# A gated cross-attention and product-key layer on eight cores: the first load in two pieces, the values' product ahead of the keys', and the second batch's attention tail moved up in the order of the feed-forward half

## The chip, the cores and the metric

One Trainium2 chip, all 8 cores in use. Each core runs the same program on its own 2 of 16 batches, with no traffic between cores. The metric is device time in microseconds (us) of the slowest core. The median of 3 runs of the kernel before is 97.38 us (97.3 to 98.46).

## What is computed

The reference, cut to what matters (T = 128 positions, 256 features, 32 query heads, 8 key heads of 8 features):

```python
# attention half
q = heads(concat([ctx, ln(x)]) @ Wq, 32)
k, v = heads(ln(x) @ Wk, 8), heads(ln(x) @ Wv, 8)
sk, sv = heads(ctx @ Wsk, 8), heads(ctx @ Wsv, 8)
scores = q @ [rep(sk), rep(k)]^T / sqrt(8) + alibi, masked to windows of 64 (ctx) and 32 (x)
x = x + tanh(g_xattn) * (softmax(scores) @ [rep(sv), rep(v)]) @ Wo
# feed-forward half: product keys, 4 heads, 8 picks a head out of 2048 experts
q1, q2 = split(ln(x) @ Wq_ffn)
s1, i1 = top_k(q1 @ keys1^T, 8);  s2, i2 = top_k(q2 @ keys2^T, 8)
best, pick = top_k(s1[:, None] + s2[None, :], 8);  idx = i1 * 128 + i2 at pick
h = silu(ln(x) . e_down[idx]) * relu(best)
x = x + tanh(g_ffn) * sum_k h_k * e_up[idx_k]
```

## The kernel before, in words

Each engine has its order of work written out by hand, and semaphores tie the orders together. The attention works in 4 parts, numbered `s` = 0 to 3: batch `b = s // 2`, and half `c = s % 2` of the heads. For each part TensorE first forms scores without a maximum (`max_scores(s)`, whose first 8 matmuls in `max_constants(s)` put mask and slopes into the bank), VectorE takes row maxima (`maxima(s)`), TensorE turns them (`turn_max(s)`), VectorE copies them (`max_copy(s)`), TensorE forms the scores again transposed with the maxima taken off (`scores(s)`), ScalarE takes the exponentials (`exps(s)`), TensorE multiplies with the values (`times_v(s)`), ScalarE copies (`o_copy(s)`), TensorE transposes (`outputs(s)`), VectorE normalises (`att_normalise(s)`). A batch closes with `transpose_o(b)`, two copies `o_t_copy`, `project_o(b)`, `att_residual(b)`, `ffn_stats(b)`, a power on GpSimd, `ffn_norm(b)`, `transpose_xn2(b)`.

The feed-forward half does not gather experts. TensorE computes all 2048 hidden values of a batch in 16 groups of 128 experts (`hidden(b, c, groups)`, 4 groups to a chunk `c`), ScalarE applies `silus`. Which experts count comes from a chain on VectorE: `top_halves`, `top_pairs`, `top_best`, `top_names`, `top_places` find places and weights, `first_hots` and `one_hots` write them as one-hot bf16 matrices in two halves, TensorE multiplies these into a dense coefficient matrix (`coefficients(b, halves)`, 96 small matmuls a half), VectorE multiplies it into the hidden values (`activations(b)`), and `up_project(b)` (16 groups, two matmul instructions each) ends the batch.

Loads are all issued by SyncE on one queue (helper `load`, L289). First `x`, then `first` (710 KB: the context transposed, the context's half of Wq, Wsk, Wk, and small constants with the identity matrix), then, once `x` has landed, `second` (385 KB: the other half of Wq, Wsv, Wv, gates), `c_bf` (640 KB: masks, positions, slopes, identity in bf16) and `wo`. After `wo` everything else is loaded one after another, each issued when the one before it has landed: iotas, keys, two pieces of Wq_ffn, 8 pieces of `down`, 8 pieces of `up`.

What sets the order around the change:

- `ctx_project_q` (L724) is TensorE's first real work and waits for all of `first`. `transpose_xn` needs the identity out of `first`, and `ctx_project_k` needs `wk_rep`, which VectorE spreads out of `first` (`spread_wk`, L476).
- `project_k(s)` with b = 1 waits for `k_ready >= s - 1`, since the bank it adds into is still being copied by `k_copy(s - 2)` on ScalarE. ScalarE's order is `k_copy(0)`, `k_copy(1)`, `v_copy(0)`, `k_copy(2)`, `k_copy(3)`.
- `max_constants(1)` waits for all four key copies and the value copy.
- `hidden(0, c)` for c of 2 and 3 waits for `o_normed >= 3`, `hidden(1, c)` for the silu of the same bank, `coefficients(0)` for both similarity copies of batch 1.
- `up_project(b)` waits for `act_ready`, which VectorE gives in two steps per batch, and for all of `up`.

TensorE's order before, from the attention of batch 0 on (all matmuls of the attention go through the helper `mm`, so that they show as L714):

Of the kernel before, what the change touches and what calls it, by code (L numbers as in the profile page):

```python
# [17 lines left out]
B = BATCHES // NCORES  # L18
# [33 lines left out]
NI1 = E // NK  # L52
NPICK = FH * FK
NG = T // 4
# [14 lines left out]
F_WK = F_WQ + KC * HID  # L69
# [18 lines left out]
def program(nc, x, first, second, wo, fwq, keys_t, down_t, up, c_bf, c_iota, out):  # L88
    st = ExitStack()
    with st:  # L90
# [6 lines left out]
        def sem(name):  # L97
            return st.enter_context(nc.semaphore(name))
# [104 lines left out]

        x_loaded = sem("x_loaded")
        first_loaded = sem("first_loaded")
        second_loaded = sem("second_loaded")
        cb_loaded = sem("cb_loaded")
        wo_loaded = sem("wo_loaded")
# [77 lines left out]
        @block.sync  # L286
        def _(sp):
            def load(dst, src, s):
                sp.dma_start(dst, src).then_inc(s, 16)  # L289

            load(x_all[:, :, :], x[:, :, :], x_loaded)
            load(first_sb[:, :], first[:, :], first_loaded)

            sp.wait_ge(x_loaded, 16)
            load(second_sb[:, :], second[:, :], second_loaded)
            load(cb[:, :], c_bf[:, :], cb_loaded)
            load(wo_sb[:, :, :], wo[:, :, :], wo_loaded)
# [12 lines left out]
            for i in range(PARTS):  # L310
                a = slice(NI1 // PARTS * i, NI1 // PARTS * (i + 1))
                load(up_sb[:, a, :], up.rearrange("(a p) n -> p a n", p=128)[:, a], up_loaded)
                sp.wait_ge(up_loaded, 16 * (i + 1))
            for b in range(B):
                sp.wait_ge(y_ready, b + 1)
                sp.dma_start(out[b, :, :], x_in[b][:, :]).then_inc(out_stored, 16)
            sp.wait_ge(out_stored, 16 * B)

        @block.gpsimd
        def _(pool):  # L320
# [13 lines left out]
            pool.memset(v_near[0:KB, :, 0, :, :], 0.0).then_inc(v_set, 1)  # L334
            pool.wait_ge(cb_loaded, 16)
            for s in range(NS):
# [11 lines left out]
        def _(act):  # L348
# [64 lines left out]
            xn_copy(1)  # L413
            k_copy(0)
            k_copy(1)
            v_copy(0)
            k_copy(2)
# [11 lines left out]
            sims_copy(0)  # L429
            exps(3, (0,))  # L430
            o_copy(2)
            exps(3, (1,))
            act.wait_ge(half_set, 1)
            nc.scalar.activation(silu_table[:, :], half_neg[:, :], ACT.Silu)
            o_copy(3)
            silus(0, (0, 1))
            o_t_copy(1, (0, 1))
            silus(0, (2, 3))
            xn2_copy(1)
            fq_copy(1)  # L440
            sims_copy(1)
            silus(1, range(4))

        @block.vector
        def _(dve):
# [137 lines left out]

            def top_names(b, ranked, turned):

# [4 lines left out]
                dve.wait_ge(dve_step, turned)  # L590
                first = mark(v.tensor_copy(w_parts[b][:, 0, :], picks_t[:, 2, :]))
                dve.wait_ge(dve_step, hot)
# [73 lines left out]
            spread_q(1)  # L666
            spread_q(2)
            maxima(0)
            spread_q(3)
            max_copy(0)  # L670
# [13 lines left out]
            best = top_halves(0)  # L684
            pairs = top_pairs(0, best)
            att_normalise(2)
            ranks_of = top_best(*pairs)
            att_normalise(3)
            names = top_names(0, *ranks_of)
            top_places(0, *names)  # L690
            att_residual(1)
            ffn_stats(1)
            first_hots(0)
            ffn_norm(1)
            one_hots(0)
# [3 lines left out]
            activations(0)  # L699
            names = top_names(1, *ranks_of)  # L700
            top_places(1, *names)
# [7 lines left out]
        def _(pe):  # L709
# [6 lines left out]
            def ctx_project_q():  # L716
                pe.wait_ge(first_loaded, 16)
                for c in range(NC):
                    for k in range(KC):
                        mm(q_ps[c], wq_sb[0][:, k, 128 * c:128 * c + 128], ctx_sb[:, :, k, :], start=(k == 0), stop=False)  # L720
# [65 lines left out]
            def max_scores(s, pieces=range(len(PIECES))):  # L786
                b, c = divmod(s, NC)
                rows = [slice(32 * g, 32 * g + 32) for g in range(NG4)]
                if 0 in pieces:
                    max_constants(s)  # L790
                for n, at, width, to in [PIECES[i] for i in pieces]:
                    for g, r in enumerate(rows):
                        last = mm(score_ps[s][:, g, to:to + width], q_own[r, b, c, n].rearrange("p j q -> p (j q)"), k_rep[r, b, c, at:at + width],
                                  start=False, stop=True)
                if len(PIECES) - 1 in pieces:
                    last.then_inc(max_filled, 1)

            def max_constants(s):
                b, c = divmod(s, NC)
                if s == 0:  # L800
                    pe.wait_ge(cb_loaded, 16)
                    pe.wait_ge(k_ready, 1)
# [15 lines left out]
            def turn_max(s):  # L818
                pe.wait_ge(max_split, s + 1)
                nc.tensor.transpose(score_ps[s][:, 0, 0:64].bitcast(BF16), m_cols[s][:, :], cb[:, B_IDENT:B_IDENT + 128]).then_inc(max_turned, 1)  # L820

# [129 lines left out]

            def coefficients(b, halves=range(2)):

                if b == 0 and 0 in halves:
                    pe.wait_ge(sims_ready, 2 * B)
                for half in halves:
                    pe.wait_ge(hots_ready, 2 * b + half + 1)
                    if b:
                        pe.wait_ge(act_ready, 2)
                    for gi in range(NG // 2):  # L960
                        gg = NG // 2 * half + gi
                        for part in range(3):
                            for pair in range(2):
                                r = slice(2 * NPICK * pair, 2 * NPICK * pair + 2 * NPICK)
                                last = mm(coef_ps[:, 2 * half + pair, 2 * NI1 * gi:2 * NI1 * gi + 2 * NI1], hot2[b][r, gg // 2, :, gg % 2],
                                          w_hot1[b][r, part, gg // 2, :, gg % 2], start=(gi == 0 and part == 0), stop=(part == 2))
                    last.then_inc(coef_filled, 1)
# [13 lines left out]

            keep_warm(16)
            ctx_project_q()
# [5 lines left out]
            project_q(1)  # L989
            project_q(2)  # L990
            max_scores(0)
            project_q(3)
            project_k(1)
            project_v(0)
            project_k(2)
            project_k(3)
            turn_max(0)
            max_scores(1)
            scores(0)
            turn_max(1)  # L1000
            scores(1)
            max_scores(2)
            times_v(0)
# [7 lines left out]
            project_o(0)  # L1011
            project_v(1)
            max_scores(3, range(3))
            transpose_xn2(0)
# [5 lines left out]
            times_v(2)  # L1020
            hidden(0, 0, (0, 1))
            outputs(2)
            hidden(0, 0, (2, 3))
            times_v(3)
            hidden(0, 1, (0,))
            outputs(3)
            hidden(0, 1, (1, 2, 3))
            hidden(0, 2, (0, 1))
            transpose_o(1)
            hidden(0, 2, (2,))  # L1030
            project_o(1)
            hidden(0, 2, (3,))
            hidden(0, 3)
            transpose_xn2(1)
            query(1)
            hidden(1, 0, (0,))
            sub_keys(1)
            hidden(1, 0, (1, 2, 3))
            coefficients(0, (0,))
            hidden(1, 1)  # L1040
            coefficients(0, (1,))
            hidden(1, 2)
            hidden(1, 3)
            up_project(0, range(11))
            coefficients(1, (0,))
            up_project(0, range(11, 14))
            coefficients(1, (1,))
            up_project(0, range(14, 16))
            up_project(1)
# [110 lines left out]
```

## Time and profile before

| | |
|---|---|
| median of 3 runs | 97.38 us |
| the profiled execution, its own time | 97.5 us |
| its span, first to last instruction of the slowest core (core 6) | 95.6 us |
| spans of the 8 cores | 93.9 to 95.6 us |
| granted TensorE clock | 1.0 on seven cores, 0.997 on one |
| DMA traffic over the span | 7.84 MB |

The profiled execution took 1.9 us more than its longest span: start and end outside the instructions. Times below are in us from the start of a core's span. "PE" is TensorE's matmuls, "DVE" VectorE, "ACT" ScalarE, "POOL" GpSimd, "SPq" the queue of SyncE. In a timeline row the first number is the start, the second the time from the first start to the last end of the instructions that were merged (x8 is eight of them), and brackets give the idle time of the engine ahead of them and what ended it. Matmuls overlap, so that the next row can start before the last has ended: what a group costs TensorE is the distance between starts.

### The profile page before, as it was taken

To read this page: it belongs to the slowest core of one execution; us is meant where nothing else is said; L and a number is where in the kernel's file an instruction comes from. 1 tells how busy PE (TensorE), PEld (TensorE's weight loads), DVE (VectorE), ACT (ScalarE), POOL (GpSimd) and SP (SyncE) were. 2 spreads that over 40 slices of the span, in tenths; PEclk is the share of its full clock that TensorE was granted. 3 is DMA by queue.
4 is the path that set the end of the run, shared out by engine and by line. 5 is a ranking of instruction groups with operands and counts; after the bars stand their busy time and mean duration, and the time that the engine had idled before them with its cause. 6 is when DMAs were issued, how large, how long until landed. Compare 5 with 4: busy or idle time off the path is not lost.

```text
span 95.6 us, 3503 instructions; the slowest of 8 cores (93.9 to 95.6 us)
## 1 busy us (share of the span) xinstructions
PE 85.1 (89%) x1564; PEld 72.3 (76%) x1564; DVE 59.6 (62%) x209; ACT 27.7 (29%) x51; POOL 6.9 (7%) x20
## 2 busy tenths in 40 slices
PE   6954999979499999898999989699999999999980
PEld 2413898969299787697998879499989987888850
DVE  4363045936506764476969595996999999952010
ACT  6200210340834407525386352434221300000000
POOL 7160030110000000200000000200000000000000
PEclk9999999999999999999999999999999999999999
DMA  2979633333222333130343223323340000001001
GB/s 32 194 237 258 242 68 102 91 117 109 70 77 87 110 97 77 56 110 7 117 110 99 60 67 110 107 63 72 99 105 10 0 0 0 7 7 55 0 0 55
DMA packets 5950, 7.84 MB, mean 82 GB/s; under 512 B 432, under 2 KB 4912, under 8 KB 5936
## 3 DMA queue, kind: packets, MB, share of 16 engines
q1 hardware_dynamic: 5936, 7.63, 28.8%
q8 instruction: 12, 0.20, 1.1%
q14 instruction: 2, 0.02, 0.1%
HBM read 7.36 MB, written 0.26 MB: 80 GB/s over the span
## 4 chain that ended last, share of the span: by engine, by line
PE 39%; DVE 23%; issue 22%; DMA 8%; ACT 3%; POOLq 1%; POOL 1%; SPq 0%
PE b_ps L714 21%; PE b_ps L978 10%; DMA first_sb<-first 8%; DVE m_neg L498 3%; DVE top_i L560 2%; PE b_ps L915 2%; DVE top_s L551 2%; DVE hs L647 1%; DVE m_neg L497 1%; DVE hs L642 1%; PE b_ps L929 1%; DVE probs L629 1%; PE b_ps L900 1%; DVE probs L282 1%; PE b_ps L885 1%
## 5 line engine op out<-in xcount | busy, mean ns | idle before, releaser
L947 PE MATMUL b_ps<-xn_t,down_sb 128*128 128x128 f32 x128 | 16.4, 279 | 0.0
L947 PEld LDWEIGHTS b_ps<-xn_t,down_sb 128*128 128x128 f32 x128 | 15.1, 192 | 0.6 <-issue 0.4
L978 PE MATMUL b_ps<-up_sb,hs 128*128 128x256 f32 x64 | 14.6, 383 | 0.0
L978 PEld LDWEIGHTS b_ps<-up_sb,hs 128*128 128x128 f32 x64 | 11.8, 190 | 1.8 <-issue 0.3
L374 ACT ACTIVATE probs<-b_ps 128x1024 f32<-128x1024 f32 x8 | 7.9, 1023 | 10.6 <-PE b_ps L714 10.6
L407 ACT ACTIVATE hs<-b_ps 128x512 f32<-128x512 f32 x8 | 4.8, 598 | 11.6 <-PE b_ps L947 11.6
L496 DVE TENSOR_REDUCE m_neg<-b_ps 128x4 f32<-128x256 f32 x4 | 1.7, 426 | 8.5 <-PE b_ps L714 8.5
L714 PEld LDWEIGHTS b_ps<-k_rep,q_own 32*128 32x128 f32 x192 | 6.1, 186 | 0.7 <-issue 0.2
L714 PE MATMUL b_ps<-q_own,k_rep 32*128 32x128 f32 x128 | 5.5, 285 | 0.6 <-DVE m_rows L509 0.6
L714 PE MATMUL b_ps<-k_rep,q_own 32*128 32x128 f32 (+2 forms) x192 | 6.0, 265 | 0.0
L498 DVE TENSOR_REDUCE m_neg<-b_ps 128x8 f32<-128x1280 f32 x4 | 5.9, 1480 | 0.0
L776 PE MATMUL b_ps<-const-bfloat16-1.0 128*128 128x512 bf16 x16 | 5.2, 498 | 0.8 <-PEq L1147 0.8
L328 POOL TENSOR_TENSOR rstd<-var_eps,half_neg 128x1 f32<-128x1 f32 x4 | 2.3, 578 | 40.7 <-DVE var_eps L462 40.6
L714 PEld LDWEIGHTS b_ps<-q_own,k_rep 32*128 32x128 f32 x128 | 4.3, 186 | 1.2 <-DVE m_rows L509 0.9
L490 DVE TENSOR_TENSOR q_own<-b_ps,first_sb 128x512 f32<-128x512 f32 x4 | 2.7, 690 | 4.0 <-PE b_ps L714 4.0
L653 DVE SCALAR_TENSOR_TENSOR x_all<-b_ps,second_sb,x_all 128x256 f32<-128x256 f32 x2 | 1.0, 478 | 6.3 <-PE b_ps L978 6.3
L776 PEld LDWEIGHTS b_ps<-const-bfloat16-1.0 128*128 128x128 bf16 x16 | 1.9, 123 | 3.6 <-issue 2.9
L714 PE MATMUL b_ps<-cb 32*128 32x512 bf16 (+2 forms) x64 | 4.0, 323 | 0.6 <-ACT k_rep L356 0.6
L915 PE MATMUL b_ps<-xn_t,fwq_sb 128*128 128x128 f32 x32 | 4.1, 281 | 0.5 <-ACT xn_t L391 0.5
L714 PE MATMUL b_ps<-probs,v_near 128*32 128x128 f32 x128 | 4.3, 275 | 0.0
L915 PEld LDWEIGHTS b_ps<-xn_t,fwq_sb 128*128 128x128 f32 x32 | 3.7, 191 | 0.7 <-ACT xn_t L391 0.7
L560 DVE FIND_INDEX8 top_i<-top_s,sims 128x8 uint32<-128x128 f32 x16 | 4.3, 284 | 0.0
(109 smaller groups left out, 140.4 us busy)
## 6 DMA issues: line engine op xcount, KB each, us to landing
down_sb<-down_t SPq DMA_DIRECT2D x8, 256.0 KB, 3.1
up_sb<-up SPq DMA_DIRECT2D x8, 256.0 KB, 2.8
first_sb<-first SPq DMA_DIRECT2D x1, 710.0 KB, 7.3
cb<-c_bf SPq DMA_DIRECT2D x1, 640.0 KB, 7.5
fwq_sb<-fwq SPq DMA_DIRECT2D x2, 256.0 KB, 2.9
second_sb<-second SPq DMA_DIRECT2D x1, 385.0 KB, 5.9
x_all<-x SPq DMA_DIRECT2D x1, 256.0 KB, 3.1
wo_sb<-wo SPq DMA_DIRECT2D x1, 256.0 KB, 7.7
```

What stands on the lines that cost most here:

```text
L328: pool.tensor_tensor(rstd[b][:, :], var_eps[b][:, :], half_neg[:, :], ALU.pow).then_inc(rstd_sem, 1)
L374: nc.scalar.activation(probs[b][:, kv:kv + 2, :], score_ps[s][:, 2 * pair:2 * pair + 2, :], ACT.Exp).then_inc(exp_done, 1)
L407: nc.scalar.activation(hs[b][:, 4 * c:4 * c + 4, :].rearrange("p a t -> p (a t)"), h_ps[c], ACT.Silu).then_inc(hs_ready, 1)
L490: v.tensor_tensor(q_own[:, b, c], q.unsqueeze(2).broadcast_to([128, NBLK, NJ, QB]), own_rows.unsqueeze(1).unsqueeze(3).broadcast_to([128, ...
L498: link(v.tensor_reduce(m_neg[s][:, :, 2:4], src[:, :, 192:512].rearrange("p g (n k) -> p g n k", n=2), AX_X, ALU.max, negate=True))
L551: best[half].append(mark(v.max(top_s[b][:, half, h], sims[b][:, half, h])))
L560: last = v.max_index(top_i[:, half, h], top_s[b][:, half, h], sims[b][:, half, h])
L714: return nc.tensor.matmul(out, lhs, rhs, start=start, stop=stop, skip_group_check=True)
L776: nc.tensor.matmul(to, one.broadcast_to([128, 128]), one.broadcast_to([128, 512]), start=True, stop=True)
L915: last = nc.tensor.matmul(fq_ps[b][h // 2][:, h % 2 * T:(h % 2 + 1) * T], fwq_sb[:, k, h * 128:(h + 1) * 128], xn2_t[b][:, k, :], start=(k ...
L947: last = nc.tensor.matmul(h_ps[c][:, i * T:(i + 1) * T], down_sb[:, k, a * NK:(a + 1) * NK], xn2_t[b][:, k, :], start=(k == 0), stop=(k == ...
L978: last = nc.tensor.matmul(up_ps[b][:, 0:HID], hs[b][:, a, :], up_sb[:, a, :], start=(a == 0), stop=(a == NI1 - 1))
```

## The change

Four edits in one, with no arithmetic changed:

1. `first` is loaded in two pieces: columns 0 to `F_WK` (context and its half of Wq, 512 KB of the 710) under a new semaphore `ctx_loaded`, the rest (198 KB) under `first_loaded`. `c_bf` is split too (352 KB, then 288 KB). 14 warm-up matmuls in place of 16.
2. In the first stage `max_constants(s)` becomes a step of its own, `project_q(3)` goes ahead of `max_scores(0)`, and `project_v(0)` and `v_copy(0)` ahead of the remaining keys.
3. `times_v(3)`, `outputs(2)`, `outputs(3)`, `transpose_o(1)`, `project_o(1)` are moved up among the groups of `hidden`; one of the two `o_t_copy(1)` goes from ScalarE to VectorE; VectorE does `att_residual(1)`, `ffn_stats(1)` ahead of `top_places(0)` and `ffn_norm(1)` ahead of `first_hots(0)`; the table load for silu on ScalarE comes after `o_copy(3)`.
4. `coefficients(0, ...)` runs in four quarters of 48 matmuls between groups of `hidden(1, ...)`; of `up_project(0)` 12, 3 and 1 groups stand around the halves of `coefficients(1)`, where there were 11, 3 and 2.

```diff
-            load(first_sb[:, :], first[:, :], first_loaded)
+            load(first_sb[:, 0:F_WK], first[:, 0:F_WK], ctx_loaded)
+            load(first_sb[:, F_WK:F_ALL], first[:, F_WK:F_ALL], first_loaded)
...
-            load(cb[:, :], c_bf[:, :], cb_loaded)
+            load(cb[:, 0:B_MASK2], c_bf[:, 0:B_MASK2], cb_loaded[0])
+            load(cb[:, B_MASK2:B_ALL], c_bf[:, B_MASK2:B_ALL], cb_loaded[1])
...
@@ ScalarE
             k_copy(0)
+            v_copy(0)
             k_copy(1)
-            v_copy(0)
...
-            exps(3, (0,))
+            exps(3)
             o_copy(2)
-            exps(3, (1,))
+            o_copy(3)
             act.wait_ge(half_set, 1)
             nc.scalar.activation(silu_table[:, :], half_neg[:, :], ACT.Silu)
-            o_copy(3)
+            o_t_copy(1, (1,))
             silus(0, (0, 1))
-            o_t_copy(1, (0, 1))
-            silus(0, (2, 3))
             xn2_copy(1)
+            silus(0, (2,))
             fq_copy(1)
             sims_copy(1)
+            silus(0, (3,))
             silus(1, range(4))
@@ VectorE
             spread_q(2)
+            spread_q(3)
             maxima(0)
-            spread_q(3)
...
             pairs = top_pairs(0, best)
+            ranks_of = top_best(*pairs)
             att_normalise(2)
-            ranks_of = top_best(*pairs)
             att_normalise(3)
-            names = top_names(0, *ranks_of)
-            top_places(0, *names)
+            matched = top_match(0, *ranks_of)
+            o_t_copy(1, 0)
+            names = top_names(0, *matched)
             att_residual(1)
             ffn_stats(1)
+            top_places(0, *names)
+            ffn_norm(1)
             first_hots(0)
-            ffn_norm(1)
             one_hots(0)
@@ TensorE
-                pe.wait_ge(first_loaded, 16)
+                pe.wait_ge(ctx_loaded, 16)
...
-            keep_warm(16)
+            keep_warm(14)
...
             project_q(2)
+            max_constants(0)
+            project_q(3)
             max_scores(0)
-            project_q(3)
+            project_v(0)
             project_k(1)
-            project_v(0)
             project_k(2)
             project_k(3)
+            max_constants(1)
             turn_max(0)
             max_scores(1)
...
             times_v(2)
             hidden(0, 0, (0, 1))
+            times_v(3)
             outputs(2)
-            hidden(0, 0, (2, 3))
-            times_v(3)
+            hidden(0, 0, (2,))
+            outputs(3)
+            hidden(0, 0, (3,))
             hidden(0, 1, (0,))
-            outputs(3)
-            hidden(0, 1, (1, 2, 3))
-            hidden(0, 2, (0, 1))
             transpose_o(1)
-            hidden(0, 2, (2,))
+            hidden(0, 1, (1,))
             project_o(1)
-            hidden(0, 2, (3,))
-            hidden(0, 3)
+            hidden(0, 1, (2, 3))
+            hidden(0, 2)
             transpose_xn2(1)
+            hidden(0, 3, (0,))
             query(1)
-            hidden(1, 0, (0,))
+            hidden(0, 3, (1,))
             sub_keys(1)
-            hidden(1, 0, (1, 2, 3))
-            coefficients(0, (0,))
-            hidden(1, 1)
-            coefficients(0, (1,))
-            hidden(1, 2)
+            hidden(0, 3, (2, 3))
+            hidden(1, 0)
+            coefficients(0, 0, (0,))
+            hidden(1, 1, (0, 1))
+            coefficients(0, 0, (1,))
+            hidden(1, 1, (2, 3))
+            coefficients(0, 1, (0,))
+            hidden(1, 2, (0, 1))
+            coefficients(0, 1, (1,))
+            hidden(1, 2, (2, 3))
             hidden(1, 3)
-            up_project(0, range(11))
-            coefficients(1, (0,))
-            up_project(0, range(11, 14))
-            coefficients(1, (1,))
-            up_project(0, range(14, 16))
+            up_project(0, range(12))
+            coefficients(1, 0)
+            up_project(0, range(12, 15))
+            coefficients(1, 1)
+            up_project(0, range(15, 16))
             up_project(1)
```

`max_constants(2)` and `max_constants(3)` stand directly ahead of their `max_scores`, as before. `turn_max(0)` waits for the second piece of `c_bf`, which also feeds the four copies `m_cols` on GpSimd. The new `top_match` is the first part of the old `top_names` (one product on VectorE and one small copy).

## Rows read from the trace of the kernel before

**Rows 1.** The page, busy time by engine: us, share, instructions.

```profile
PE 85.1 (89%) x1564; PEld 72.3 (76%) x1564; DVE 59.6 (62%) x209; ACT 27.7 (29%) x51; POOL 6.9 (7%) x20
```

**Rows 2.** Spans and granted clock of the cores.

```profile
core 1: 94.8 us, clock 1.000
...
core 6: 95.6 us, clock 1.000
```

**Rows 3.** The chain that ended last, start and us.

```profile
1.17 7.29 DMA first_sb<-first
```

**Rows 4.** Timeline of SyncE's queue, the issue of `second`.

```profile
3.84 0.33 SPq L289 DMA_DIRECT2D second_sb<-second  x1
```

**Rows 5.** The page, DMA issues: KB each, median us from issue to landing.

```profile
second_sb<-second SPq DMA_DIRECT2D x1, 385.0 KB, 5.9
```

**Rows 6.** Timeline of GpSimd, first stage.

```profile
11.78 1.00 POOL L338 COPY m_cols<-cb 128x128 bf16<-128x128 bf16 x4 [5.27 <-DMA cb<-c_bf]
```

**Rows 7.** Timeline of TensorE, core 6, first stage.

```profile
8.51 1.99 PE L714 MATMUL b_ps<-first_sb 128*128 128x256 f32 x8 [2.52 <-DMA first_sb<-first]
10.34 0.60 PE L783 MATMUL b_ps<-first_sb,xn 128*128 128x128 f32 x4
...
15.04 1.43 PE L714 MATMUL b_ps<-k_rep,q_own 32*128 32x64 f32 x48
16.40 0.71 PE L714 MATMUL b_ps<-xn_t,second_sb 128*128 128x128 f32 x4
...
18.50 1.16 PE L714 MATMUL b_ps<-xn_t,wk_rep 128*128 128x128 f32 x8
...
20.31 0.61 PE L714 MATMUL b_ps<-cb 32*128 32x512 bf16 x8 [0.59 <-ACT k_rep L356]
20.75 1.43 PE L714 MATMUL b_ps<-k_rep,q_own 32*128 32x64 f32 x48
...
25.15 0.23 PE L820 MATMUL b_ps<-cb,m_cols 128*128 128x128 bf16 x1 [1.11 <-DVE m_cols L505]
```

**Rows 8.** Timeline of ScalarE, core 6: value and key copies.

```profile
18.62 0.32 ACT L363 COPY v_near<-b_ps 128x192 f32<-128x192 f32 x1 [0.65 <-PE b_ps L714]
...
19.61 0.65 ACT L356 COPY k_rep<-b_ps 128x256 f32<-128x256 f32 x2
```

**Rows 9.** Timeline of TensorE, core 6, feed-forward half.

```profile
57.17 1.13 PE L900 MATMUL b_ps<-wo_sb,o_t 128*128 128x256 f32 x4 [0.40 <-ACT o_t L386]
...
61.00 0.44 PE L906 MATMUL b_ps<-first_sb,xn 128*128 128x128 f32 x2 [0.47 <-DVE xn L465]
61.90 2.05 PE L915 MATMUL b_ps<-xn_t,fwq_sb 128*128 128x128 f32 x16 [0.46 <-ACT xn_t L391]
...
80.49 1.37 PE L714 MATMUL b_ps<-probs 64*128 64x32 bf16 x96 [0.21 <-DVE probs L282]
81.78 1.56 PE L978 MATMUL b_ps<-up_sb,hs 128*128 128x256 f32 x6
83.28 1.50 PE L714 MATMUL b_ps<-probs 64*128 64x32 bf16 x96
84.70 8.16 PE L978 MATMUL b_ps<-up_sb,hs 128*128 128x256 f32 x36
```

**Rows 10.** Timeline of VectorE, core 6, feed-forward half.

```profile
55.83 0.69 DVE L603 TENSOR_REDUCE pick_i<-val_r 128x64 f32<-128x512 f32 x1
...
58.41 0.48 DVE L534 SCALAR_TENSOR_TENSOR x_all<-b_ps,second_sb,x_all 128x256 f32<-128x256 f32 x1 [0.94 <-PE b_ps L900]
...
60.53 0.41 DVE L465 TENSOR_SCALAR xn<-x_all,mv,rstd 128x256 f32<-128x256 f32 x1
...
84.82 1.42 DVE L647 TENSOR_TENSOR hs<-b_ps,hs 128x256 f32<-128x256 f32 x4 [1.05 <-PE b_ps L714]
```

**Rows 11.** Timeline of TensorE on core 1: its wait for `up`.

```profile
74.47 5.02 PE L978 MATMUL b_ps<-up_sb,hs 128*128 128x256 f32 x22 [0.25 <-DMA up_sb<-up]
```

**Rows 12.** The warm-up matmuls, core 6: duration ns least, median, most; first and last start.

```profile
L776 PE MATMUL b_ps<-const-bfloat16-1.0 x16: 380/454/634, 0.8 to 5.6; 128*128 128x512 bf16 x16
```

More of the change, by code:

```diff
@@ L204, in program @@
         x_loaded = sem("x_loaded")
+        ctx_loaded = sem("ctx_loaded")
         first_loaded = sem("first_loaded")
         second_loaded = sem("second_loaded")
-        cb_loaded = sem("cb_loaded")
+        cb_loaded = [sem("cb_loaded0"), sem("cb_loaded1")]
         wo_loaded = sem("wo_loaded")
@@ L334, in _ @@
             pool.memset(v_near[0:KB, :, 0, :, :], 0.0).then_inc(v_set, 1)
-            pool.wait_ge(cb_loaded, 16)
+            pool.wait_ge(cb_loaded[1], 16)
             for s in range(NS):
@@ L582, in top_best, with top_match @@
                 return ranked, mark(v.transpose(picks_t[:, 2, :], picks[:, 2, :]))
-            def top_names(b, ranked, turned):
+            def top_match(b, ranked, turned):
                 dve.wait_ge(dve_step, ranked)
@@ L590, in top_names @@
                 dve.wait_ge(dve_step, turned)
-                first = mark(v.tensor_copy(w_parts[b][:, 0, :], picks_t[:, 2, :]))
+                return hot, mark(v.tensor_copy(w_parts[b][:, 0, :], picks_t[:, 2, :]))
+            def top_names(b, hot, first):
                 dve.wait_ge(dve_step, hot)
@@ L699, in _ @@
             activations(0)
-            names = top_names(1, *ranks_of)
+            names = top_names(1, *top_match(1, *ranks_of))
             top_places(1, *names)
@@ L788, in max_scores @@
                 rows = [slice(32 * g, 32 * g + 32) for g in range(NG4)]
-                if 0 in pieces:
-                    max_constants(s)
                 for n, at, width, to in [PIECES[i] for i in pieces]:
@@ L800, in max_constants @@
                 if s == 0:
-                    pe.wait_ge(cb_loaded, 16)
+                    pe.wait_ge(cb_loaded[0], 16)
                     pe.wait_ge(k_ready, 1)
@@ L819, in turn_max @@
                 pe.wait_ge(max_split, s + 1)
+                if s == 0:
+                    pe.wait_ge(cb_loaded[1], 16)
                 nc.tensor.transpose(score_ps[s][:, 0, 0:64].bitcast(BF16), m_cols[s][:, :], cb[:, B_IDENT:B_IDENT + 128]).then_inc(max_turned, 1)
@@ L950, in hidden, with coefficients @@
                     last.then_inc(h_filled, 1)
[L952 to L956, printed above, removed]
+            def coefficients(b, half, quarters=range(2)):
+                if 0 in quarters:
+                    if b == 0 and half == 0:
+                        pe.wait_ge(sims_ready, 2 * B)
                     pe.wait_ge(hots_ready, 2 * b + half + 1)
@@ L959, in coefficients @@
                         pe.wait_ge(act_ready, 2)
[L960 to L966, printed above, removed]
+                for gi in range(NG // 4 * quarters[0], NG // 4 * (quarters[-1] + 1)):
+                    gg = NG // 2 * half + gi
+                    for part in range(3):
+                        for pair in range(2):
+                            r = slice(2 * NPICK * pair, 2 * NPICK * pair + 2 * NPICK)
+                            last = mm(coef_ps[:, 2 * half + pair, 2 * NI1 * gi:2 * NI1 * gi + 2 * NI1], hot2[b][r, gg // 2, :, gg % 2],
+                                      w_hot1[b][r, part, gg // 2, :, gg % 2], start=(gi == 0 and part == 0), stop=(part == 2))
+                if 1 in quarters:
                     last.then_inc(coef_filled, 1)
@@ L1001, in _ @@
             scores(1)
+            max_constants(2)
             max_scores(2)
@@ L1012, in _ @@
             project_v(1)
+            max_constants(3)
             max_scores(3, range(3))
```

## The prediction, made before the changed kernel was run

> **What bounds the kernel now.** I read the busy times first: TensorE works 89% of the span, VectorE 62% [rows 1]. So the time is TensorE's work plus the places where it stands still, and a change of order can only win back those. Next the cores: the slowest ends at 95.6 us, core 1 at 94.8 [rows 2]. All run the same program, so the spread comes from loads. On core 6 the whole of `first` lands 7.29 us after its issue at 1.17, so at 8.46 [rows 3], and TensorE has by then been idle for 2.52 us since its warm-up [rows 7]. Then I went down TensorE's timeline and noted each later stop. In the first stage it waits 0.59 us for key copies and 1.11 us for VectorE's maxima [rows 7]. In the second half it waits 0.40, 0.47 and 0.46 us around the close of batch 1's attention, and 0.21 us for the second batch's one-hots [rows 9]. After that it runs to the end without a stop: 36 matmul instructions in 8.16 us [rows 9]. The waits that I name after 8.5 us come to 3.24 us, plus 2.52 ahead.
>
> The profiled execution took 97.5 us, 1.9 more than its span. Its own time is 0.12 above the median of the runs, 97.38. I sum against 97.5 and take the 0.12 off at the end. About 2% (1.95 us) is what a measurement of this kernel can tell from no change.
>
> **Edit 1, the split load.** `ctx_project_q` is 8 matmuls that hold TensorE for 10.34 - 8.51 = 1.83 us [rows 7]. It no longer waits for the tail of `first`. The transposes behind it do, and so does `ctx_project_k`, which needs the spread weights. The gain is therefore the smaller of 1.83 us and the lead of the context piece over the tail. SyncE could issue `second` at 3.84, which is when `x` had landed [rows 4]. From there to 8.46, 4.62 us, the queue finished the 710 KB of `first`. The context piece is 512 KB of these, 72%, so by proportion it lands at 3.84 + 3.33 = 7.17, a lead of 1.29 us. The bounds are 0 (both pieces wait for the same slow stragglers) and 1.83. I take 1.3. Two warm-up matmuls less cost nothing on this core, since they end at 5.99, ahead of either landing.
>
> Other loads keep up. `second` lands at 3.84 + 5.9 = 9.7 [rows 4, 5]. It is needed after the transposes and `ctx_project_k`, whose 8 matmuls have the size of `ctx_project_q`: at 10.34 + 0.4 + 1.8 = 12.5 now, 10.7 with the largest shift. All of `c_bf` has landed by 11.78 [rows 6]. Its first use, 0.44 us (20.75 - 20.31) ahead of the pieces at 15.04 [rows 7], is at 14.6, after the shift not before 12.8. GpSimd's four copies take 1.00 us from there [rows 6] and are wanted only by the maxima, after 15. SyncE issues two more loads of about 0.4 us each, the first while `x` is still on its way, the second ahead of `wo`, which is wanted after 30 us.
>
> Here a rule speaks against the split. The Trainium skill (DMA: Bandwidth & Descriptors, section Bandwidth) says to batch loads to at least 1 MiB, as each DMA has a fixed cost near 2 us. Taken in series, that would put the tail at about 10.5 and lose 0.7 us net; but here `second`, issued while `first` was under way, landed 1.3 us behind it [rows 3, 4, 5], so fixed parts overlap, and the sum does without that charge.
>
> **Edit 2, values ahead of keys.** I follow it in the clock of before. The constants end at 15.04; `project_q(3)` takes about 0.55 (8 matmuls like its four take 1.16) plus one more change of shape, so the pieces start near 15.65, take 16.40 - 15.04 = 1.36, and `project_v(0)` starts at 17.0, against 17.5 before [rows 7]. ScalarE's value copy starts 1.12 after that (18.62 - 17.5): 18.1. It lasts 0.99 to 19.1, and `k_copy(1)` now stands behind it: 0.33, to 19.45 [rows 8]. `project_k(3)` waits for exactly that copy. Its result can be copied 0.6 later, at 20.1, and the last key copy ends near 20.4. Only then come the constants of part 1 (0.44), `turn_max(0)` (0.1, formerly hidden in the 0.59 wait), and the pieces start near 21.1, where they started at 20.75. So this edit loses 0.35 us. Behind it VectorE's maxima of part 1 set TensorE's 1.11 us stop [rows 7], so the loss goes through in full. Bounds: a gain of 0.45 (the value copy's lead kept whole) and a loss of 0.5.
>
> **Edit 3, the tail of batch 1's attention.** Ahead of `project_o(1)` stand 6 groups of `hidden`, not 11. A group is 4 matmuls; 16 of that shape take 2.05 us [rows 9], so a group about 0.47. `project_o(1)` moves from 57.17 to about 54.7. Its own wait of 0.40 shrinks to some 0.2, as the two copies now run on two engines: 54.5. The residual follows 58.41 - 57.17 = 1.24 later, at 55.75 [rows 9, 10]. From the residual to the normalised rows VectorE took 2.12 us (60.53 - 58.41) [rows 10]. But now `top_places(0)` stands in between, and lasts from 55.83 to 57.47 (58.41 less its idle 0.94), 1.64 us [rows 10]. It starts when the statistics are out, about 1.3 after the residual, at 57.1, and ends at 58.7. The transposes can start at 59.2. TensorE has 0.97 us of `project_o(1)` and 6 groups to do: 54.5 + 1.0 + 2.8 = 58.3, then waits 0.9. The next wait of 0.46 is filled with one group of `hidden`. New waits: 0.2 + 0.9 + 0.1 = 1.2 against 1.33 before. The work saved on the way is small, since VectorE's chain, not the order on TensorE, sets the second wait: a gain of 0.1, bounds -0.3 and +1.0.
>
> **Edit 4, quarters and the end.** TensorE has two more turns from wide to small matmuls and back. In rows 9 six instructions of `up_project` between two coefficient blocks cost 83.28 - 81.78 = 1.50, where six in the long run cost 6 x 8.16 / 36 = 1.36: 0.14 for entering and leaving. The small block has a like cost, so two extra turns are 0.3 to 0.6. Against it, the second block there took 84.70 - 83.28 = 1.42 where the first took 1.29; shorter blocks may save such 0.13. I take a net loss of 0.2, bounds -0.1 and +0.6. At the end VectorE's chain starts some 1.9 us earlier (transposes at 59.1 for 61.0) and loses about 1 of it waiting for the later coefficients, so the 0.21 wait at 80.49 goes. But after the last coefficient block only one group of `up_project(0)`, 0.45, covers the product that `up_project(1)` waits for: 0.12 to start, and half of 1.42 [rows 9, 10], 0.83 in all; two groups covered it. A new wait of 0.38. Together a loss of 0.17, bounds 0 and 0.4.
>
> **Sum.** -1.3 + 0.35 - 0.1 + 0.2 + 0.15 = -0.7. 97.5 - 0.7 = 96.8, and 0.12 less for the median: 96.7, rounded down to 96.6 since some cores have a longer lead. Its own range is 96.0 to 97.2.
>
> **Rivals.**
> - **All of it comes** (0.22). The lead is 1.83, the order of keys costs nothing and the batch 1 waits mostly go: 1.83 + 0.21 + 0.5 to 1.0 is 2.5 to 3.0, so 94.3 to 94.9; with the lead at 1.3, 95.3. For it: the waits are real and all four edits aim at them. Against it: VectorE's `top_places` ahead of `ffn_norm(1)`, and ScalarE's queue.
> - **The pieces land together** (0.18), and the kernel is slower. The queue served 710 KB in 4.62 us, while `second`, 385 KB, came 1.3 us behind [rows 3, 4, 5], so the last stragglers of `first` were late, not its bulk. If both pieces wait for such stragglers, the lead is near 0. Below a lead of 0.6 the other terms (+0.6) win; at 0 it is 97.4 + 0.6 = 98.0, at 0.3 97.7.
> - **The chain of `up` loads takes over** (0.07). All later loads are serial and don't move. Core 1 already waited for `up` until 74.47 and ended at 94.8 [rows 2, 11]. A core whose TensorE comes earlier meets the same landing: 94.8 + 1.9 = 96.7 and no better, whatever else is gained.
> - **The clock falls** (0.05). Warm-up matmuls took 634 ns at most and 380 ns at least [rows 12], the pace of TensorE's lower and upper clock level. With 14 of them and the context at 7.8, the idle time grows past the present 2.52 us, which left the clock at 1.0 [rows 2, 7]. If the clock falls there, the work of 8.5 to 12 us doubles: 97.4 - 0.7 + 3.5 = 100.2. The Trainium skill (TensorE: Matmul & The Clock Gate, Part 1) says that an idle engine is throttled to half its clock; the trace shows no fall after 2.52 us.
>
> **The numbers.** Forecast 0.48, rivals 0.22, 0.18, 0.07, 0.05. Faster by over 2% (under 95.4): the first rival, 0.21. Slower by over 2% (over 99.3): the clock, 0.05. Within: 0.74. For 8 in 10 the range is 95.0 to 97.9: it leaves out half of the first rival, the far end of the second, and the clock.
>
> **What would show it.** Edit 1: `ctx_project_q` starting about 1.3 us ahead of `first_loaded`, the transposes at about 8.5. Edit 2: a stop of about 0.5 us ahead of `project_k(3)`, released by ScalarE's key copy. Edit 3: `transpose_xn2(1)` waiting 0.9 us for VectorE, with `top_places` in front of it. Edit 4: a wait ahead of `up_project(1)` for the product, none ahead of `coefficients(1)`. The prediction is wrong if the lead is under 0.6 or over 1.7, or if the key order costs nothing.

## The result and the profile after

The changed kernel is slightly slower: a ratio of 1.0042 to the kernel before, with a 95% interval of 1.0021 to 1.0063. The medians of 32 runs each are 98.42 and 97.73 us. The medians take in every run, and the ratio leaves out the disturbed ones, in the changed kernel those in which some core had a granted clock below 0.99. So the change is within the 2%, but on the other side of no change than I forecast. The 98.42 lies above my range, and so does the median of the changed kernel's runs that are compared, 98.06.

The page of the changed kernel, busy time by engine:

```profile
PE 86.9 (90%) x1562; PEld 72.5 (75%) x1562; DVE 60.3 (62%) x210; ACT 27.2 (28%) x50; POOL 6.8 (7%) x20
```

Spans of two of its cores; core 4 is the slowest:

```profile
core 4: 96.7 us, clock 1.000
...
core 6: 96.1 us, clock 0.997
```

TensorE is busy for 86.9 us of 96.7, where [rows 1] had 85.1 of 95.6: 1.8 us more work as the profile counts it, and 0.7 us less idle time.

Because the order is fixed by hand, the stretches between two marks on TensorE are the same on every core to 0.02 us wherever no load and no stop of the instruction supply interferes. That makes the comparison easy. The table gives distances between starts, read from the timelines of all 8 cores of each profiled execution (mean for the first row and the last two, median for the others):

| stretch | before | after | difference |
|---|---|---|---|
| tail of `first` landed to first transpose | 1.85 | 0.96 | -0.89 |
| transposes to constants of part 0 | 4.26 | 4.26 | 0 |
| constants of part 0 to constants of part 1 | 5.71 | 6.44 | +0.73 |
| constants of part 1 to its turned maxima | 4.84 | 5.21 | +0.37 |
| turned maxima of part 1 to part 2 | 7.26 | 7.26 | 0 |
| turned maxima of part 2 to first group of `hidden` | 15.94 | 15.94 | 0 |
| first group of `hidden` to `up_project`, mean (least) | 27.35 (26.85) | 26.93 (26.81) | -0.42 (-0.04) |
| start of `up_project` to last residual | 17.50 | 17.87 | +0.37 |

To these comes the tail's own landing (taken as VectorE's first copy out of it): 7.62 us in the mean of the cores before, 8.00 after. Five of the eight stretches moved: the first by edit 1, the next two by edit 2, the last two by edits 3 and 4. With the landing they add to -0.89 + 0.38 + 0.73 + 0.37 - 0.42 + 0.37 = +0.54 us in this pair of executions, where the ratio of many says +0.4. Here is the first stage on the slow core, TensorE first, which answers to [rows 7]:

```profile
8.03 1.99 PE L722 MATMUL b_ps<-first_sb 128*128 128x256 f32 x8 [1.81 <-DMA first_sb<-first]
9.86 0.60 PE L791 MATMUL b_ps<-first_sb,xn 128*128 128x128 f32 x4
...
14.12 0.61 PE L722 MATMUL b_ps<-cb 32*128 32x512 bf16 x8
14.66 0.71 PE L722 MATMUL b_ps<-xn_t,second_sb 128*128 128x128 f32 x4
15.31 1.54 PE L722 MATMUL b_ps<-k_rep,q_own 32*128 32x64 f32 x48
...
17.79 1.16 PE L722 MATMUL b_ps<-xn_t,wk_rep 128*128 128x128 f32 x8
19.41 0.68 PE L722 MATMUL b_ps<-xn_t,wk_rep 128*128 128x128 f32 x4 [0.46 <-ACT k_rep L359]
20.56 0.61 PE L722 MATMUL b_ps<-cb 32*128 32x512 bf16 x8 [0.46 <-ACT k_rep L359]
21.10 0.23 PE L828 MATMUL b_ps<-cb,m_cols 128*128 128x128 bf16 x1
21.26 1.54 PE L722 MATMUL b_ps<-k_rep,q_own 32*128 32x64 f32 x48
...
25.77 0.23 PE L828 MATMUL b_ps<-cb,m_cols 128*128 128x128 bf16 x1 [1.10 <-DVE m_cols L508]
```

ScalarE's timeline in the same stage, the answer to [rows 8]:

```profile
17.91 0.32 ACT L366 COPY v_near<-b_ps 128x192 f32<-128x192 f32 x1 [4.42 <-PE b_ps L722]
...
18.90 0.65 ACT L359 COPY k_rep<-b_ps 128x256 f32<-128x256 f32 x2
20.13 0.37 ACT L359 COPY k_rep<-b_ps 128x256 f32<-128x256 f32 x1 [0.59 <-PE b_ps L722]
```

The value copy now stands ahead of the second key copy. TensorE waits 0.46 us for that one at 19.41, and 0.46 again for the last at 20.56: 0.92 us in place of the 0.59 of [rows 7]. The turn of the maxima, which used to stand inside the wait, now follows the constants: 0.70 us from 20.56 to 21.26, against 0.44 before. Two rows of TensorE, core 6, of the kernel before show where it stood: the constants of part 0, and the turn, 0.81 us ahead of the constants of part 1 at 20.31.

```profile
14.60 0.61 PE L714 MATMUL b_ps<-cb 32*128 32x512 bf16 x8
...
19.50 0.22 PE L820 MATMUL b_ps<-cb,m_cols 128*128 128x128 bf16 x1
```

The first piece of `first` in the page's DMA issues: with the issue at 1.17 it lands at 8.0, and 0.55 us later, at 8.58, VectorE starts on the tail.

```profile
first_sb<-first SPq DMA_DIRECT2D x1, 512.0 KB, 6.8
```

TensorE's timeline from the close of batch 1's attention on:

```profile
55.33 1.13 PE L908 MATMUL b_ps<-wo_sb,o_t 128*128 128x256 f32 x4
...
59.90 0.44 PE L914 MATMUL b_ps<-first_sb,xn 128*128 128x128 f32 x2 [0.76 <-DVE xn L468]
...
60.80 2.05 PE L923 MATMUL b_ps<-xn_t,fwq_sb 128*128 128x128 f32 x16
...
76.03 5.35 PE L986 MATMUL b_ps<-up_sb,hs 128*128 128x256 f32 x24
81.31 1.37 PE L722 MATMUL b_ps<-probs 64*128 64x32 bf16 x96
...
85.82 0.70 PE L986 MATMUL b_ps<-up_sb,hs 128*128 128x256 f32 x2
86.83 7.14 PE L986 MATMUL b_ps<-up_sb,hs 128*128 128x256 f32 x32 [0.32 <-DVE hs L653]
```

VectorE's, with `top_places(0)` from 57.77 on standing between statistics and normalisation, as in [rows 10] nothing did:

```profile
56.50 0.48 DVE L537 SCALAR_TENSOR_TENSOR x_all<-b_ps,second_sb,x_all 128x256 f32<-128x256 f32 x1 [0.52 <-PE b_ps L908]
...
57.77 0.68 DVE L609 TENSOR_REDUCE pick_i<-val_r 128x64 f32<-128x512 f32 x1
...
59.20 0.20 DVE L622 CAST ib<-picks_t 128x64 bf16<-128x64 f32 x1
59.43 0.41 DVE L468 TENSOR_SCALAR xn<-x_all,mv,rstd 128x256 f32<-128x256 f32 x1
```

The three waits of [rows 9], 1.33 us in all, have become one of 0.76. The wait of 0.21 for the one-hots has gone, and one of 0.32 for the product has come, ahead of the last 32 instructions. I expected both.

### The profile page after: what moved, and what is told of

Its sections match the earlier page's. It is cut to its first block, busy times and chain, and to the rows that moved or that the text cites. A ratio compares the mean times of both kernels' runs of the same rounds, so it can differ in the third digit from the quotient of the medians.

```text
span 96.7 us, 3502 instructions; the slowest of 8 cores (95.0 to 96.7 us)
## 1 busy us (share of the span) xinstructions
PE 86.9 (90%) x1562; PEld 72.5 (75%) x1562; DVE 60.3 (62%) x210; ACT 27.2 (28%) x50; POOL 6.8 (7%) x20
## 4 chain that ended last, share of the span: by engine, by line
PE 75%; DVE 10%; DMA 7%; ACT 2%; issue 2%; POOL 1%; SPq 0%
PE b_ps L722 34%; PE b_ps L986 14%; PE b_ps L955 13%; DMA first_sb<-first 7%; PE b_ps L923 4%; PE b_ps L937 2%; PE b_ps L908 2%; PE b_ps L893 2%; DVE m_neg L501 1%; PE b_ps L899 1%; DVE x_all L537 1%; DVE stats L463 1%; PE b_ps L914 1%; DVE xn L468 1%; DVE hs L653 1%
## 5 line engine op out<-in xcount | busy, mean ns | idle before, releaser
L955 PE MATMUL b_ps<-xn_t,down_sb 128*128 128x128 f32 x128 | 16.9, 280 | 0.0
L653 DVE TENSOR_TENSOR hs<-b_ps,hs 128x256 f32<-128x256 f32 x8 | 2.8, 416 | 3.2 <-PE b_ps L722 3.2
```

The costliest lines, as they stand in the source:

```text
L653: last = v.tensor_tensor(h, coef_of[:, 1, pair, 8 * c:8 * c + 8], h, ALU.mult)
L955: last = nc.tensor.matmul(h_ps[c][:, i * T:(i + 1) * T], down_sb[:, k, a * NK:(a + 1) * NK], xn2_t[b][:, k, :], start=(k == 0), stop=(k == ...
```

## The experiments

My theory was that the four edits add up: edit 2 costs about what edit 1 wins, and edit 4 what edit 3 wins. The rival: they act on each other (an earlier start is given back later, at a load or at VectorE's chain), so that the parts alone would say little.

**Each edit alone on the kernel before.** Edit 1 (the split of `c_bf` and the warm-up are cut to a comment here):

```diff
-            load(first_sb[:, :], first[:, :], first_loaded)
+            load(first_sb[:, 0:F_WK], first[:, 0:F_WK], ctx_loaded)
+            load(first_sb[:, F_WK:F_ALL], first[:, F_WK:F_ALL], first_loaded)
+            # c_bf in two loads as well, 14 warm-up matmuls
```

> The kernel before with edit 1 alone (first and c_bf in two pieces, 14 warm-up matmuls). Theory A (the stages of the two traces add up): the context's product runs in the lead of the first piece, 0.5 to 1.35 us by core in the trace of after, so the transposes start 0.5 to 1.35 us after the tail's landing in place of 1.85, and everything behind them is unchanged: 0.7 to 0.9 us faster, about 96.9, ratio 0.991. Rival B (the second load makes the tail land later and the split gives nothing): ratio 1.000 or more, with the tail landing over 0.5 us later than the single load's mean of 7.7.

Measured: 0.9948 (0.992 to 0.9976). Faster, but by 0.5 us, not 0.8. The lead was there (1.03 us in the mean), and the order behind it unchanged. But the tail landed at 8.03 in the mean. The rival had a point: not all, but half of the lead is paid for by a later tail.

Edit 2, in the orders of TensorE and ScalarE (VectorE's `spread_q(3)` moves ahead of `maxima(0)` with it):

```diff
             project_q(2)
+            max_constants(0)
+            project_q(3)
             max_scores(0)
-            project_q(3)
+            project_v(0)
             project_k(1)
-            project_v(0)
             project_k(2)
             project_k(3)
+            max_constants(1)
             turn_max(0)
             max_scores(1)
@@ ScalarE
+            v_copy(0)
             k_copy(1)
-            v_copy(0)
```

> The kernel before with edit 2 alone (constants as a step, the last query projection ahead of the pieces, values ahead of the keys). Theory A: the stretch from the constants of part 0 to those of part 1 grows from 5.71 to 6.44 us, and from there to the turned maxima of part 1 from 4.84 to 5.20: 1.09 us slower, ratio 1.011. Rival B (these stretches grow because the start was moved against loads, not because of the order): here the start is that of before, so they stay 5.71 and 4.84 and the ratio is 1.000.

Measured: 1.0122 (1.0069 to 1.0174), with 6.44 and 5.21 us in the two stretches. Theory A, to the digit. The start has nothing to do with it.

Edit 3 (the order of the second half, without quarters):

> The kernel before with edit 3 alone (the close of batch 1's attention moved up, coefficients still in halves, up_project still 11, 3, 2). Theory A: from the first group of hidden to the start of up_project takes 27.02 us before and 26.82 in after, where two extra turns between wide and small matmuls cost 0.3 to 0.5; so without them 26.4 us, and the wait of 0.21 ahead of the second batch's coefficients is gone: 0.7 us faster, ratio 0.993. Rival B (VectorE's chain sets the end and the earlier close buys nothing): 27.0 us and ratio 1.000.

Measured: 0.9939 (0.9909 to 0.9969), least stretch 26.22 us against 26.85, and no wait for the one-hots on any core. The slowest core's timeline from the transposes on:

```profile
58.65 0.44 PE L909 MATMUL b_ps<-first_sb,xn 128*128 128x128 f32 x2 [0.76 <-DVE xn L465]
...
69.22 0.81 PE L719 MATMUL b_ps<-hots 64*128 64x32 bf16 x51
70.56 0.72 PE L719 MATMUL b_ps<-hots 64*128 64x32 bf16 x45 [0.53 <-issue]
...
79.74 1.36 PE L719 MATMUL b_ps<-probs 64*128 64x32 bf16 x96
```

The block of 96 small matmuls stops in its middle for 0.53 us with nothing to wait for. I come back to that.

Edit 4:

```diff
-            coefficients(0, (0,))
-            hidden(1, 1)
-            coefficients(0, (1,))
-            hidden(1, 2)
+            coefficients(0, 0, (0,))
+            hidden(1, 1, (0, 1))
+            coefficients(0, 0, (1,))
+            hidden(1, 1, (2, 3))
+            # ... and the other two quarters in hidden(1, 2)
-            up_project(0, range(11)) ... range(11, 14) ... range(14, 16)
+            up_project(0, range(12)) ... range(12, 15) ... range(15, 16)
```

> The kernel before with edit 4 alone (coefficients of batch 0 in quarters, up_project 12, 3, 1). Theory A: two more turns between wide and small matmuls, 0.4 us, and 0.3 us of wait for the product ahead of the last 16 groups: 0.4 to 0.7 us slower, ratio 1.005. Rival B (quarters avoid stops of the instruction supply, which cost cores 1, 2 and 5 of before 0.7 to 1.0 us in this stretch): no stretch from the first group of hidden to up_project above 27.6 us on any core, and ratio 1.000 or less.

Measured: 1.0048 (1.0022 to 1.0074). The stretch is 27.43 to 27.45 us on all eight cores, with no stop in it: 0.58 above the least of before. Each theory has half of it: the turns cost their price always, and in return the stops are gone. One quarter and what follows, on core 3 of this kernel:

```profile
66.40 0.77 PE L714 MATMUL b_ps<-hots 64*128 64x32 bf16 x48
67.10 1.16 PE L945 MATMUL b_ps<-xn_t,down_sb 128*128 128x128 f32 x8
68.19 0.77 PE L714 MATMUL b_ps<-hots 64*128 64x32 bf16 x48
```

A pair of quarter and two groups takes 1.79 us. The sum of the four ratios' differences is -0.52 + 1.22 - 0.61 + 0.48 = +0.57%, and the whole change measured +0.42%. So the edits add, as far as intervals of 0.3 to 0.5% on each can tell. But edit 2 costs more than twice what edit 1 wins, where I had thought them alike.

**Edit 2 taken apart.** The values ahead of the keys alone, and the early query projection alone, both with `turn_max(0)` in its old place:

> The kernel before with half of edit 2: the values' product and their copy ahead of the remaining keys on both engines, but the last query projection behind the pieces and the turn of the maxima ahead of the constants of part 1, as before. Theory A (the value copy of 0.98 us stands ahead of the second key copy, which the last key projection waits for): the constants of part 1 start 6.1 us after those of part 0 (5.71 before, 6.44 with the whole edit), and 4.84 from there to the turned maxima: 0.4 us slower, ratio 1.004. Rival B (the value copy's place costs nothing, the early query projection costs it all): 5.71 and ratio 1.000.

Measured: 1.0067 (1.0042 to 1.0093), 6.23 us between the constants, 4.84 behind. Right in kind, 0.52 us for 0.4.

> The kernel before with the other half of edit 2: the last query projection between the constants and the pieces of part 0 (and VectorE's spread of it ahead of the maxima), keys and values in the old order, the turn ahead of the constants. Theory A (each goes through to the value copy): the pieces start 0.65 to 0.7 us later, the value copy and both last key copies with them by about 0.35: 6.05 us between the constants, 4.84 behind, 0.35 us slower, ratio 1.0035. Rival B (all of the loss of edit 2 is from the value copy's place): 5.71 and 1.000.

Measured: 1.0047 (1.0018 to 1.0076), 6.12 and 4.84 us. Either half loses 0.4 to 0.5 us alone; together they lose 0.73, as both push the same last key copy. The remaining 0.36 is the turn, which I put back in the changed kernel:

```diff
-            max_constants(1)
             turn_max(0)
+            max_constants(1)
```

> The changed kernel with turn_max(0) back ahead of max_constants(1), where it stood. Theory A (the turn now stands between constants and pieces, outside TensorE's wait for the key copies): 4.84 us from the constants of part 1 to the turned maxima in place of 5.20, constants to constants stays 6.44: 0.36 us less than the changed kernel, ratio to before 1.0005. Rival B (the turn only swaps places with the constants): ratio 1.004.

Measured: 1.0003 (0.9976 to 1.0029). The stretches are 6.44 and 4.84 us. From its timeline:

```profile
18.69 0.68 PE L722 MATMUL b_ps<-xn_t,wk_rep 128*128 128x128 f32 x4 [0.46 <-ACT k_rep L359]
...
19.84 0.61 PE L722 MATMUL b_ps<-cb 32*128 32x512 bf16 x8 [0.41 <-ACT k_rep L359]
20.28 1.42 PE L722 MATMUL b_ps<-k_rep,q_own 32*128 32x64 f32 x48
```

Constants to pieces is 0.44 again, and the turn lies in the wait of the key copy. So 0.73 + 0.36 = 1.09 us of edit 2 is accounted for.

**Where the lead goes.** Only `first` in two pieces, `c_bf` whole, 16 warm-up matmuls:

> The kernel before with first in two pieces and nothing else of edit 1 (c_bf whole, 16 warm-up matmuls). Theory A (the split of first carries all of edit 1, and it makes the tail land later, 7.9 us in the mean of the cores against 7.4 for the single load, so that about half of the context piece's lead of 0.9 is lost): ratio 0.995 as with all of edit 1, tail's landing 7.7 to 8.1. Rival B (the two more loads for c_bf hold back the tail): tail at 7.4 and ratio 0.991.

Measured: 0.9947 (0.9912 to 0.9981), lead 0.92 us, tail at 7.74. So the other parts of edit 1 do nothing that these runs show, and the two more loads for `c_bf` aren't what holds the tail back. Over the profiled executions the single load landed at 7.26 to 7.62 in the mean of the cores (before, edits 2, 3, 4 alone, and the query projection alone), the tail of the split one at 7.64 to 8.03 (the eight kernels with the split). The means of these are 7.37 and 7.81. Each is one execution, but the two sets don't overlap. The values-only profile is left out here, since on one of its cores the load landed at 9.89; with it, at 7.69, the sets would overlap and the first mean would be 7.42. So the 0.44 is rough, and why the tail lands later was not tried.

**The end.** The changed kernel with `up_project(0)` in 11, 3 and 2 groups again:

> The changed kernel with up_project(0) back to 11, 3 and 2 groups around the second batch's coefficients. Theory A (one group does not cover the product, a wait of 0.32 us ahead of the last 16 groups): from the start of up_project to the last residual 17.5 us or less in place of 17.87, no wait for the product, 0.3 to 0.4 us less than the changed kernel: ratio to before 1.000. Rival B (the wait comes back ahead of the first coefficients of batch 1, for the one-hots): 17.8 us, ratio 1.004.

Measured: 0.9994 (0.9954 to 1.0033). The mean from the start of `up_project` to the last residual is 17.22 us, for 17.87, and TensorE has no wait left there:

```profile
80.27 1.37 PE L722 MATMUL b_ps<-probs 64*128 64x32 bf16 x96
81.56 1.56 PE L986 MATMUL b_ps<-up_sb,hs 128*128 128x256 f32 x6
83.06 1.40 PE L722 MATMUL b_ps<-probs 64*128 64x32 bf16 x96
84.39 8.16 PE L986 MATMUL b_ps<-up_sb,hs 128*128 128x256 f32 x36
```

One group moved costs 0.65 us of that stretch, of which 0.32 is the wait. Another 0.25 is that the two instructions ahead of the wait take 0.70 us to their end, where two of the long run hold TensorE for 0.45. Some of the rest is a stop in the second block (0.15 to 0.31 us, on 4 of the 8 cores of the changed kernel, 0.28 us on one core of this one).

**What the good half is worth.** Edits 1 and 3 together:

> Edits 1 and 3 together without 2 and 4. Theory A (the edits add, since nothing else waits for them): ratios 0.9948 and 0.9939 make 0.989, some 1.1 us faster than before. Rival B (with the start and the close both earlier, the chain of up loads or VectorE's chain for batch 1 takes over): a wait for up ahead of up_project on the slow cores, or a wait for the one-hots ahead of the second batch's coefficients, and a ratio of 0.994.

Measured: 0.9841 (0.9793 to 0.989), at the edge of better than the sum, 0.9887. Then with the normalisation moved:

```diff
             ffn_stats(1)
+            ffn_norm(1)
             top_places(0, *names)
-            ffn_norm(1)
```

> As the one before, but VectorE normalises batch 1 ahead of top_places(0). Theory A (the 0.76 us wait ahead of transpose_xn2(1) is there because top_places stands in front of the normalisation): the wait goes, the stretch from hidden to up_project falls from 26.2 to 25.5 us; VectorE's own chain gets 0.66 us later by the wait for GpSimd, which gives back up to 0.4 ahead of the second batch's coefficients: ratio to before 0.985 to 0.989. Rival B (VectorE's chain for batch 1 sets the end): the whole 0.7 comes back there, ratio 0.989 or more.

Measured: 0.9799 (0.9769 to 0.9829), better than either theory had it, stretch 25.31 us on most cores, the wait of 0.76 gone. Part came back: 0.36 to 0.37 us of waiting for the one-hots on five of the eight cores. And on core 0 the loads of `up` had become the end:

```profile
68.01 3.84 PE L955 MATMUL b_ps<-xn_t,down_sb 128*128 128x128 f32 x32
73.63 5.02 PE L986 MATMUL b_ps<-up_sb,hs 128*128 128x256 f32 x22 [1.79 <-DMA up_sb<-up]
```

So two loads of `up` at a time, under two semaphores in turn:

```diff
-                load(up_sb[:, a, :], ..., up_loaded)
-                sp.wait_ge(up_loaded, 16 * (i + 1))
+                load(up_sb[:, a, :], ..., up_loaded[i % 2])
+                if i:
+                    sp.wait_ge(up_loaded[(i - 1) % 2], 16 * ((i - 1) // 2 + 1))
```

> Edits 1 and 3 with VectorE's normalisation of batch 1 ahead of top_places(0), and two loads of up on their way at a time in place of one. Theory A (the serial chain of up loads has become the end on some cores: one core of that kernel waited 1.8 us for it): no wait for up on any core, the slow end of the runs goes, ratio to before 0.975 to 0.980. Rival B (two at a time make other transfers late, the instruction supply above all): more stops with no releaser in TensorE's small matmuls, ratio 0.980 or more.

Measured: 0.9774 (0.9736 to 0.9811), median 94.92 us beside 97.33. No core waits for `up`, and the spans lie close:

```profile
core 4: 93.0 us, clock 1.000
core 5: 91.9 us, clock 0.999
core 6: 91.7 us, clock 1.000
```

This is the fastest version of the study. Its interval overlaps that of the one before it, so the step from 0.9799 to 0.9774 is not shown by the ratio, only by the wait that is gone. The rival of more stops did not come: one core of eight is longer than 25.4 us in the stretch up to `up_project`.

## Why the prediction was wrong

The forecast was -0.7 us, the comparison says +0.4 (1.0042 of 97.7 us). By the prediction's steps:

- **What bounds the kernel: right but for one sentence.** Every microsecond found is a stop or a turn on TensorE. The stretches not touched are unchanged to 0.02 us in the median. But the spread between the cores comes not from loads alone, as I wrote after reading core 6: cores 2 and 5 of the kernel before stop for 0.99 us each in a block of small matmuls.
- **Edit 1, the lead: right in kind, too large.** I took the 1.3 us from the proportion of bytes and charged nothing for the second load. The lead was 0.87 in the mean, only 0.55 on the slowest core (8.03 to 8.58), and the tail landed 0.44 later. The net gain was 0.5 us. The sentence that fixed parts overlap was right, as no 2 us were paid; the step to "charge nothing" was not. The price that I worked out with the Trainium skill (DMA: Bandwidth & Descriptors, section Bandwidth) had the right sign for the tail, but 0.44 us came in place of 2, and in place of the 0.7 us that it would have lost, the split gained 0.5. The Trainium skill (DMA: Bandwidth & Descriptors, section Anatomy of one DMA) gives the 2 us for loads issued from GpSimd, where this kernel issues from SyncE.
- **Edit 2: the term that decided.** I had the mechanism, the wait of `project_k(3)` behind the value copy, and sized it at 0.35 us. It is 1.09. I placed each step a little too early: the pieces after `project_q(3)` start 1.19 us behind the constants, not 1.05, the value copy 2.60 behind the pieces, not 2.45, `project_k(3)` starts 0.18 after the end of the copy that releases it, not at once, and the last key copy follows 0.72 after it, not 0.6. Each change of shape was charged once where it is paid at both sides. And the turn was taken as 0.1 us where, outside the wait, it costs 0.36. The bounds, a gain of 0.45 and a loss of 0.5, did not hold it.
- **Edit 3: right mechanism, too small.** The wait ahead of `transpose_xn2(1)` with `top_places` in front of it is there, 0.76 for my 0.9. But the other two waits, for which I kept 0.3, went altogether. Alone the edit gives 0.6 us, where I had 0.1 plus the 0.21 at the end.
- **Edit 4: as forecast in kind, near the far bound.** The turns cost 0.58 us (bounds -0.1 to 0.6), the new wait is 0.32 for my 0.38. The savings by shorter blocks, for which I took off up to 0.3, do exist but only on the cores that would have stopped. For the slowest core that came out about even: edits 1, 2 and 3 alone sum to 1.0009, and the changed kernel with the groups put back, which is those three and the quarters, measured 0.9994. What cost was the end, for which I had 0.15: 0.65 us in its stretch, and 1.0042 against 0.9994 in the ratios.
- **The rivals.** The best case, 2.5 to 3.0 us, had the key order at nothing, and it cost 1.09. The landing rival (lead below 0.6) describes the slowest core of the profiled run, but not the mean; the deciding loss came from elsewhere. The chain of `up` loads showed as a wait of 0.52 us on core 1 of the changed kernel, and bound a faster version. The clock stayed at 0.997 or above in the profiled execution, though TensorE idled for 2.59 us on core 6, and it has no part in the 1.0042. But of the 34 executions of the changed kernel on record, 12 have one or two single cores at a granted clock of 0.979 to 0.983, 2 us and more longer than the others; of the 75 of the kernel before whose clocks are on record, 2 do. None of these 14 was traced, so where the clock fell is open, and so is whether the change makes it fall more often.

Summed with measured terms: -0.5 + 1.09 - 0.6 + 0.5 = +0.5 us, and +0.4 was measured.

## What to carry to other kernels

When an order written by hand is changed, an operation that stood in a wait costs nothing there and its full price anywhere else: look first for what hid in the stop that is being moved. And when two engines hand work back and forth (projection, copy, projection into the same bank), a short copy must stand ahead of a long one if anything waits for the short one. Cut a change of several edits into its parts before judging it: here two good ones worth 1.1% and two bad ones worth 1.7% made a change that looked like nothing.

## What was not expected of the hardware

A run of 96 matmuls of 64x32, about 13 ns apart, sometimes stops in its middle, after 51 to 55 of them, with no semaphore in the way. It is always the second of a batch's two blocks. In the ten kernels that have batch 0's coefficients in halves, 21 of 80 core traces show such a stop there, between 0.15 and 1.19 us. Core 2 and core 5 of the kernel before lost 0.99 us each. In the four kernels with quarters of 48, none of 32 do, at a fixed price of 0.58 us for two more turns.

The profile only calls the stop "issue", but the packet records of the traces tie it to the supply of instructions. Over both batches and all 14 profiles there are 49 such stops of 0.15 us or more. In each of them a packet of 16 KB of the kind `instruction`, on queue 8, ends 1.26 to 1.59 us before TensorE goes on: on core 2 of the kernel before at 69.29, and TensorE goes on at 70.73. In the 59 second blocks of batch 0 that don't stop, the 54th matmul comes 1.31 to 2.06 us after such a packet, so it was there in time. No run moved the packet itself.

Two profiles show what the clock costs when it does fall to its lower level (1.2 GHz). In the values-only kernel the load came late on core 2, TensorE idled for 3.09 us, and its granted clock was 0.50 from 10 to 14 us: the 8 matmuls of the context took 3.78 us in place of 1.99. In the kernel with edits 1 and 3, core 1 stopped for 1.19 us in the small matmuls, the granted clock was 0.66 in the mean from 70 to 75 us, and 32 matmuls behind the stop took 5.47 us in place of 3.84. One row of each, in this order:

```profile
9.91 3.78 PE L714 MATMUL b_ps<-first_sb 128*128 128x256 f32 x8 [3.09 <-DMA first_sb<-first]
...
69.88 5.47 PE L955 MATMUL b_ps<-xn_t,down_sb 128*128 128x128 f32 x32
```
